# A transformer layer on 8 cores: first-stage loads and evacuation, z copies, late heads and tail put in another order

### What is the reference?

```python
def layer(x):                       # x: [2048, 2048], per core
    n = layernorm(x)
    q, k, v = (einsum('sd,hed->hse', n, W) for W in (W_Q, W_K, W_V))
    s = where(causal, -1e9, einsum('hse,hme->hsm', q, k) / sqrt(128))
    z = einsum('hsm,hme->hse', softmax(s), v)
    x = x + einsum('hse,hde->sd', z, W_O)
    g = layernorm(x)
    logits = g @ Wr.T + br
    h = einsum('nd,erd->ner', g, A)
    y = einsum('ner,eor->neo', h, B) / 64
    return x + max(softmax(logits)) * y[argmax(logits)]
```

### What was edited?

- First stage: x tile 0 is loaded in four pieces, each with its semaphore; `wvp` (first V weights) is issued when piece 2 has landed, and x tile 2 no longer waits for `wvp`; TensorE makes V of tile t-2 rather than t-1, VectorE and ScalarE copy out one tile later to match; the loads of `wqk` 2 and `wrT` come after ten more tiles' scales. ScalarE runs one small Identity at its start.
- Steps: in steps of large tiles with no other unit, the z copy comes ahead of the exponentials rather than behind them. Each GpSimd slot for `wo`, `fa` and `fb` pieces now issues two pieces, where every second did.
- Late heads: one load piece per step, z of the first tiles ahead of x; the `pv` of head 14 come one step later for seven of the eight; in the last four late odd steps `o_evac` comes ahead of `row_max`.
- Tail: the whole projection of tile 15 comes ahead of the experts of tile 13; the last three tiles' expert outputs are split three chunks and one around `experts_turn`; the last store is issued on SyncE in place of GpSimd.

```diff
-PV_B = {3: 4, 4: 7, 2: 8, 5: 11, 1: 12, 6: 15, 0: 16, 7: 18}
+PV_B = {3: 4, 4: 8, 2: 9, 5: 12, 1: 13, 6: 16, 0: 17, 7: 19}
+PV_C = {3: 4, 4: 7, 2: 8, 5: 11, 1: 12, 6: 15, 0: 16, 7: 18}
-                   for p, g in (PV_B if h in LATE else PV_A).items()))
+                   for p, g in (PV_A if h < 14 else PV_B if h == 14 else PV_C).items()))
 # TensorE, first stage
-            for t in range(NT + 1):
+            for t in range(NT + 2):
...
-                if t >= 1:
-                    pe.wait_ge(xT_ev, t)
-                    v_unit(0, t - 1)
+                if t >= 2:
+                    pe.wait_ge(xT_ev, t - 1)
+                    v_unit(0, t - 2)
 # TensorE, tail
-            for i in range(NT):
-                more = i + 2 < NT
-                if more:
-                    out_proj(i + 2, 0)
-                    out_proj(i + 2, 1)
-                    out_proj(i + 2, 2)
+            for i in range(NT - 3):
+                out_proj(i + 2, 0)
+                out_proj(i + 2, 1)
+                out_proj(i + 2, 2)
                 experts_in(i)
...
+            for dmc in range(4):
+                out_proj(NT - 1, dmc)
+            for i in range(NT - 3, NT):
+                experts_in(i)
+                experts_out(i - 1, range(3))
+                experts_turn(i)
+                experts_out(i - 1, range(3, 4))
+            experts_out(NT - 1, range(4))
 # VectorE
                 for q in range(4):
+                    if t == 0:
+                        dve.wait_ge(x_q[q], 16)
                     then_own(dve.bn_stats(bst[:, q, :], xst[:, t % 6, q*512:(q+1)*512]))
...
-                if t >= 1:
-                    xT_evac(t - 1)
+                if t >= 2:
+                    xT_evac(t - 2)
             for seq in range(256):
+                late = seq in (249, 251, 253, 255)
+                if late:
+                    o_evac(0, (seq - 249) // 2)
                 row_max(seq)
 # ScalarE
-                if t >= 2:
-                    v_evac(0, t - 2)
+                if t >= 3:
+                    v_evac(0, t - 3)
...
+                free = tile_at(seq) >= 8 and not units and seq in PV_AT
+                if free:
+                    z_evac(PV_AT[seq])
                 exps(seq)
...
-                if seq in PV_AT:
+                if seq in PV_AT and not free:
                     z_evac(PV_AT[seq])
 # GpSimd
+            pool.wait_ge(x_q[2], 16)
             pool.dma_start(out=wvp[:]..., in_=wv_d[0]).then_inc(wv_ld, 16)
...
-                            if k % 2 and pieces < 96:
+                            if pieces < 96:
                                 load_wo(pieces)
 # SyncE
-                if t == 2:
-                    sp.wait_ge(wv_ld, 16)
+                if t == 0:
+                    for q in range(4):
+                        sp.dma_start(out=xst[:, 0, q*512:(q+1)*512], ...).then_inc(x_q[q], 16)
+                    return
...
-                if 6 <= n < 14:
-                    load_fa(n - 6)
-                if 9 <= n < 13:
-                    xt_load(0, n - 9)
-                if 13 <= n < 17:
-                    load_z(0, n - 13)
-                elif 18 <= n < 22:
-                    load_z(1, n - 18)
-                elif 22 <= n < 26:
-                    xt_load(1, n - 22)
-                elif 26 <= n < 30:
-                    xt_load(2, n - 26)
+                if 5 <= n < 9:
+                    load_fa(n - 5)
+                elif 9 <= n < 13:
+                    load_z(0, n - 9)
+                elif 13 <= n < 17:
+                    xt_load(0, n - 13)
+                elif 17 <= n < 21:
+                    xt_load(1, n - 17)
+                elif 21 <= n < 25:
+                    load_z(1, n - 21)
+                elif 25 <= n < 29:
+                    load_fa(n - 21)
+                elif n == 31:
+                    for q in range(4):
+                        xt_load(2, q)
...
+            t = P3[NT - 1]
+            for q in range(4):
+                sp.wait_ge(y_ev, 4 * NT + q - 3)
+                sp.dma_start(out=out_d[t*128:(t+1)*128, 512*q:512*q+512], ...).then_inc(out_end, 16)
```

More of the change, by code:

```diff
@@ L135, in take @@
         banks[key] = len(banks) % 2
-    for t in range(NT + 1):
-        if t >= 1:
-            take(("v", 0, t - 1))
+    for t in range(NT + 2):
+        if t >= 2:
+            take(("v", 0, t - 2))
         if 5 <= t < NT and t % 2:
@@ L179, in build_program @@
         wr_ld = sem("wr_ld")
+        x_q = [sem(f"x_q{i}") for i in range(4)]
         x_ld = [sem(f"x_ld{i}") for i in range(6)]
@@ L227, in build_program @@
         y_ev = sem("y_ev")
+        out_end = sem("out_end")
         out_st = [sem(f"out_st{i}") for i in range(NXT)]
@@ L304, in build_program @@
         mv = const("mv", [128, 2, 2], F32, 16)
+        idw = const("idw", [128, 1], F32, 4)
         epsv = const("epsv", [128, 1], F32, 4)
@@ L461, in experts_turn, with experts_out @@
                 mm.then_inc(ht_mm, 1)
-            def experts_out(i):
+            def experts_out(i, chunks):
                 pe.wait_ge(ht_ev, i + 1)
@@ L467, in experts_out @@
                     pe.wait_ge(z_ev, 128)
-                for dmc in range(4):
+                for dmc in chunks:
                     if i:
@@ L509, in _ @@
             out_proj(1, 3)
-            for i in range(NT):
-                more = i + 2 < NT
-                if more:
-                    out_proj(i + 2, 0)
-                    out_proj(i + 2, 1)
-                    out_proj(i + 2, 2)
+            for i in range(NT - 3):
+                out_proj(i + 2, 0)
+                out_proj(i + 2, 1)
+                out_proj(i + 2, 2)
                 experts_in(i)
[L517 to L520, removed]
+                out_proj(i + 2, 3)
                 experts_turn(i)
-                if more and i:
-                    experts_out(i - 1)
-            experts_out(NT - 1)
+                if i:
+                    experts_out(i - 1, range(4))
+            for dmc in range(4):
[6 more added lines that the diff above has]
+            experts_out(NT - 1, range(4))
         @block.vector
@@ L534, in ln_stats @@
             def ln_stats(t):
-                dve.wait_ge(x_ld[t % 6], 16 * (t // 6 + 1))
                 if t:
+                    dve.wait_ge(x_ld[t % 6], 16 * (t // 6 + (1 if t % 6 else 0)))
                     dve.wait_ge(ln_aggr, t)
                 for q in range(4):
+                    if t == 0:
+                        dve.wait_ge(x_q[q], 16)
                     then_own(dve.bn_stats(bst[:, q, :], xst[:, t % 6, q*512:(q+1)*512]))
@@ L651, in _ @@
                     normalize(seq - 1)
-                if seq in (249, 251, 253, 255):
-                    o_evac(0, (seq - 249) // 2)
+                if late:
                     g_stats(0, (seq - 249) // 2)
@@ L660, in _ @@
             g_moments(1)
[L661 to L666, removed]
+            for t in range(NT - 3):
+                for dmc in range(3):
+                    o_evac(t + 2, dmc)
+                    g_stats(t + 2, dmc)
                 route(t)
                 h_evac(t)
[L669 to L673, removed]
+                o_evac(t + 2, 3)
+                g_stats(t + 2, 3)
+                g_moments(t + 2)
+                ht_evac(t)
                 if t:
@@ L676, in _ @@
                         y_evac(t - 1, dmc)
-                if not more:
-                    ht_evac(t)
+            for dmc in range(4):
+                o_evac(NT - 1, dmc)
+                g_stats(NT - 1, dmc)
+            g_moments(NT - 1)
+            for t in range(NT - 3, NT):
+                route(t)
+                h_evac(t)
+                y_evac(t - 1, 0)
+                y_evac(t - 1, 1)
+                ht_evac(t)
+                y_evac(t - 1, 2)
+                y_evac(t - 1, 3)
             for dmc in range(4):
@@ L735, in route_exp @@
                 act.activation(expl[:], lg[:], AF.Exp, bias=lmn[:], accum_out=sume[:]).then_inc(r_exp, 1)
-            for t in range(NT + 2):
+            act.wait_ge(c_idb, 2)
+            act.activation(idw[:], idb[:, 0:1], AF.Identity)
+            for t in range(NT + 3):
                 if t < NT:
                     ln_apply(t)
-                if t >= 2:
-                    v_evac(0, t - 2)
+                if t >= 3:
+                    v_evac(0, t - 3)
                 if 6 <= t <= NT and t % 2 == 0:
@@ L765, in _ @@
                 route_exp(t)
-                if t + 2 < NT:
+                if t < NT - 3:
                     g_apply(t + 2)
+                if t == NT - 4:
+                    g_apply(NT - 1)
         @block.gpsimd
@@ L869, in _ @@
             ln_scale(3)
-            load_first(2)
-            pool.dma_start(out=wrT[:].rearrange("p c e -> p (c e)"), in_=wr_d).then_inc(wr_ld, 16)
             for t in range(4, NT):
                 ln_scale(t)
+                if t == 10:
+                    load_first(2)
```

(24 more changed lines are left out.)

### What does the profiler show before the change?

The page is one execution under the profiler, slowest core; times in us unless marked ns, Lnnn a source line. Parts: engine busy times, 40 slices in busy tenths (PEclk is TensorE's granted clock), DMA queues, the critical chain, the costliest instruction groups (busy, mean ns, idle before and its releaser), DMA issues.

```text
span 1398.5 us, 26121 instructions; the slowest of 8 cores (1381.3 to 1398.5 us)
## 1 busy us (share of the span) xinstructions
PE 1301.5 (93%) x8256; PEld 759.3 (54%) x8256; DVE 760.2 (54%) x1600; ACT 571.6 (41%) x1217; POOL 254.7 (18%) x527
## 2 busy tenths in 40 slices
PE   2798999999999999999999998998789999999997
PEld 2564665666566466556656654665444444444443
DVE  4664546555554654564565465655465444445544
ACT  2454545555554555554455454555442101101100
POOL 2113111111111111111111111100002113323212
PEclk9899999999999999999999999999899999999999
DMA  8918979979998998999799798965976787686664
GB/s 199 301 59 117 127 109 144 128 116 122 142 133 107 142 134 109 135 138 124 109 146 128 114 139 122 136 104 104 177 147 140 133 159 150 152 155 122 140 119 136
DMA packets 395460, 189.47 MB, mean 135 GB/s; under 512 B 329632, under 2 KB 379552, under 8 KB 393152
## 3 DMA queue, kind: packets, MB, share of 16 engines
q1 hardware_dynamic: 344912, 113.69, 49.3%
q0 software_dynamic: 50416, 74.11, 33.0%
HBM read 121.18 MB, written 28.84 MB: 107 GB/s over the span
## 4 chain that ended last, share of the span: by engine, by line
PE 76%; DMA 9%; DVE 5%; issue 4%; ACT 3%; SPq 2%; POOL 1%; DVEq 0%; ACTq 0%; POOLq 0%
PE acc L373 26%; PE acc L362 13%; PE sc L435 13%; PE acc L410 7%; PE sc L393 7%; PE sc L452 4%; DMA pT<-pbig 3%; DMA gT<-gb 2%; DVE negm L563 2%; ACT pbig L722 2%; DMA wvp<-wv 2%; PE acc L472 2%; DMA xst<-x 2%; PE sc L472 2%; SPq L952 1%
## 5 line engine op out<-in xcount | busy, mean ns | idle before, releaser
L373 PE MATMUL acc<-xnT,wqk 128*128 128x512 bf16 x2048 | 463.3, 379 | 2.7 <-ACT zs L710 2.4
L563 DVE TENSOR_REDUCE negm<-sc 128x1 f32<-128x1024 f32 (+7 forms) x256 | 241.6, 985 | 206.4 <-PE sc L393 188.6
L373 PEld LDWEIGHTS acc<-xnT,wqk 128*128 128x128 bf16 x2048 | 196.0, 98 | 222.3 <-issue 5.7
L722 ACT ACTIVATE pbig<-sc,nmx 128x1024 bf16<-128x1024 f32 (+7 forms) x256 | 234.7, 923 | 101.3 <-DVE nmx L566 100.6
L362 PE MATMUL acc<-wvp,xnT 128*128 128x256 bf16 x2048 | 249.1, 276 | 0.7 <-DMA wvp<-wv 0.7
L362 PEld LDWEIGHTS acc<-wvp,xnT 128*128 128x128 bf16 x2048 | 196.6, 99 | 32.0 <-issue 5.2
L435 PE MATMUL sc<-woT,zin 128*128 128x512 bf16 x900 | 204.0, 379 | 0.0
L393 PE MATMUL sc<-kT,qT 128*128 128x512 bf16 (+3 forms) x640 | 160.8, 349 | 14.8 <-ACT pbig L722 10.9
L410 PE MATMUL acc<-pT,vs 128*128 128x256 bf16 x1024 | 135.3, 276 | 28.4 <-DMA pT<-pbig 20.9
L435 PEld LDWEIGHTS sc<-woT,zin 128*128 128x128 bf16 x900 | 87.9, 98 | 105.2
L557 DVE TENSOR_REDUCE nmx<-sc 128x1 f32<-128x256 f32 (+7 forms) x128 | 96.6, 755 | 68.4 <-PE sc L397 68.0
(11 more groups left out here) (80 smaller groups left out, 1137.8 us busy)
## 6 DMA issues: line engine op xcount, KB each, us to landing
xst<-x SPq DMA_DIRECT2D x16, 1024.0 KB, 15.7
out<-xt POOLq DMA_DIRECT2D x64, 256.0 KB, 3.2
xt<-x POOLq DMA_DIRECT2D x52, 256.0 KB, 11.7
woT<-wo POOLq DMA_DIRECT2D x64, 128.0 KB, 5.2
wqk<-wq POOLq DMA_DIRECT2D x60, 128.0 KB, 4.0
zd<-zs SPq DMA_DIRECT2D x120, 64.0 KB, 3.3
wvp<-wv POOLq DMA_DIRECT2D x56, 128.0 KB, 4.4
wqk<-wk POOLq DMA_DIRECT2D x56, 128.0 KB, 4.0
```

What stands on the lines that cost most here:

```text
L373: mm = pe.matmul(acc[b][:, 0:512], wqk[:, n % 3, dc, :], xnT[:, j, dc, :], start=(dc == 0), stop=(dc == DC-1))
L563: then_own(dve.tensor_reduce(negm[:, r, c:c+1], sc[n % 3][:, 0:min(1024, keys - 1024 * c)], axis=AX.X, op=ALU.max, negate=True))
L722: act.activation(p_rows(seq)[:, 1024*c:1024*c+w], sc[n % 3][:, 0:w], AF.Exp, bias=nmx[:, seq % 4:seq % 4 + 1], accum_out=sums[:, seq % 4, ...
```

### What were the times without the change?

| | before |
|---|---|
| time, median of 3 runs | 1396.39 us (1394.31 to 1397.61) |
| the profiled execution's own time | 1400.08 us |
| its span, slowest of 8 cores | 1398.5 us (1381.3 to 1398.5 us) |
| TensorE matmul (PE) busy | 1301.5 us, 93% |
| VectorE (DVE) busy | 760.2 us, 54% |
| ScalarE (ACT) busy | 571.6 us, 41% |
| GpSimd (POOL) busy | 254.7 us, 18% |
| chain that ended last | PE 76%, DMA 9%, DVE 5%, issue 4%, ACT 3% |

### Faster or slower?

The kernel now needs 0.55% less time.

The changed kernel took 1388.8 us (median of 7 runs) against 1397.61 us for the kernel before (7 runs); the ratio is 0.9945, 95% interval 0.9925 to 0.9964. That is 0.55%, or about 7.7 us, faster. (The medians here are over all runs; every ratio leaves out executions in which one die ran at a lower clock, which is why a median and its ratio can differ a little.)

The account below looks back on a forecast made before the run. TensorE was taken to set the end, so removed waits were booked as time: 12 (first stage) + 1 (z copies) + 6 (late heads) + 4.5 (tail) = 23.5 us off 1396.4 us, about 1373; predicted 1374 us, range 1363 to 1388 us.

Parts of the forecast that it names:

- The z copies, 1 us off: Steps: z copies ahead of lone exponentials can touch 6.4 us of TensorE's waits; 1 us was booked as gain.
- the way to a slower kernel at 34 us: Heads 0 to 9: `wo`, `fa`, `fb` pieces twice as dense make `pv` wait, about 1407 us; chance of slower 0.04.
- the late heads' rate of waits: `pv` waits of 16.4 us in 200 us, against 4.6 us in 750 us; assumed over some 450 us for the slower case.
- First stage, 12 us: Start: with x first and `wvp` following, 12 us of TensorE's 34.9 us wait for normalized tiles go.
- from there TensorE should run nearly without a stop: First stage: after `wvp` lands, estimated at 22 to 25 us, TensorE hardly waits; about two thirds of the wait stay.
- Late heads, 6 us: Late heads: fewer loads and a step more room take a third of `pv`'s 16.4 us wait for transposes.
- Tail, 4.5 us: Tail: the 4.0 us of waits for `gT` go, and the last store on SyncE takes 0.5 us off.

### Why was the prediction wrong?

Forecast were 1374 us with a range of 1363 to 1388 us, by a sum of 12 us from the first stage, 1 us from the z copies, 6 us from the last two heads and 4.5 us from the tail. Measured was a gain of about 7.7 us (1388.8 us, ratio 0.9945). The direction was right; the size was wrong.

**Main cause: two parts of the change, the z copies ahead of the exponentials (booked as 1 us off) and the denser load pieces (booked as free), turned into waits for other transfers, and heads 0 to 11 lost nearly 13 us.** Heads 0 and 1 grew from 116.3 to 124.1 us and heads 2 to 11 from 593.0 to 598.1 us (means over the cores). With the pieces single again and the load that the z copies ran into issued one step earlier, heads 0 to 11 took 702.1 us, where the kernel before took 709.3 us and the changed one 722.2 us.

- *The z copies, 1 us off.* The waits they remove were sized rightly: the waits for z copies fell from about 8.3 to 2.0 us in heads 2 to 11. What failed is the step from a removed wait to removed time. TensorE reached the V projection of the next pair of heads sooner and waited there for the last piece of `wvp`: 9.6 us, where it had been about 1 us. GpSimd issues that piece only after the first exponentials of step 2 of an even head, and before the change it landed 3.1 us after its issue, with V starting at 3.2 us. After the change it is issued no sooner and lands 3.6 us after its issue, so V started 0.5 us later than before, counted from the scores of step 2; and 2.8 us of these heads went to a lower clock, where the kernel before lost none. With the copies put back behind, the waits changed places and the time stayed (ratio 0.9933). With the load pieces of `wo`, `fa` and `fb` single again and the last two pieces of `wvp` issued one step earlier, the waits for `wvp` vanished, heads 2 to 11 fell to 585.8 us, 7.2 us below the kernel before, and the kernel took 1373.1 us (ratio 0.9835); with single pieces alone these heads took 597.5 us and the kernel 1388.0 us (0.9908). That pair of runs differs in the place of the load alone and shows it as the cause. It was not tried with the z copies behind.
- *The denser load pieces, named as the way to a slower kernel at 34 us and left out of the sum.* They are not twice as dense, as the prediction says, but a third denser: every second slot already held two, so heads 0 and 1 get 24 pieces where they had 18. They did cost, about 7 us in heads 0 and 1 of the changed kernel (117.0 us with single pieces) and 4 to 6 us in three other runs with the same pieces and first stage (121.1 to 122.6 us). On one core a transpose took 13.05 us, TensorE stood 6.98 us, and its clock fell to half meanwhile. The prediction spread the late heads' rate of waits over 450 us; the cost came in stalls at the start. It was partly paid back: heads 12 and 13, rid of the pieces, gained 5.3 us, a term that the sum lacked; 2.6 us of it went when the pieces were single again. In the kernel before, the denser pieces alone changed nothing (ratio 1.0006), so it takes the new first stage as well; why was not found.
- *First stage, 12 us: the term was three times too large; head 0 started 4.0 us earlier (115.0 to 111.0 us).* That `wvp` would land at 22 to 25 us was right (23.9 us). What failed is "from there TensorE should run nearly without a stop". V of tile 0 now stands behind the transposes of tile 2, so it began at 29.3 us on the slowest core, later than before (26.1 us); and x tiles 2 to 5 landed at 20.7, 27.6, 34.2 and 38.4 us, beside `wvp` and two `wqk` loads on the same DMA engines. The DMA share stood at 0.99 to 1.02 from 10 to 50 us: putting a full pipe in another order moved the wait, and TensorE kept 29.7 of its 34.9 us. With those `wqk` loads after x tiles 2 and 3, head 0 started at 105.5 us; that is 9.5 us off, most of the 12.
- *Late heads, 6 us: right in kind, 8.5 us measured.* With the table and the loads as before, these heads took 108.9 us instead of 104.2 us, so 4.7 us are theirs. That this is close to the 6 is in part luck: the 16.4 us were the slowest core's, over a stretch that holds much of heads 12 and 13 too (mean over the cores 9.0 us), while in the last two heads alone the mean wait for large tiles fell by three quarters, from 7.5 to 1.8 us, rather than by a third. The rest goes with 3.5 us of waits for the copies of the projection (`o_evac`), which vanish where that copy comes earlier; that was read from the traces, not tested alone.
- *Tail, 4.5 us: 2.5 us on the mean core.* The 4.0 us of waits for `gT` were those of the slowest core; the mean over the cores was 0.6 us, and the tail hardly moved (334.6 to 334.5 us). The last store was undersized instead: from the last matmul to the end it took 4.5 us after 6.9 us, where 0.5 us had been allowed for SyncE; the store was not put back on GpSimd alone.

### What carries over to other kernels?

Before booking a removed wait as time, look at what the freed engine meets next and at the slack of that transfer: here a load was issued by a step's progress and landed 0.1 us ahead of its use, so 6 us of removed waits bought nothing until its issue was moved a step forward. A load that is "off the path" still shares the DMA engines with the transposes that are on it; where it is packed denser, look for a stall at each transpose beside it, here in the first steps of head 0. Read a wait on all cores, not on the slowest alone, before it enters a sum.

### What did the runs show of the hardware?

One late transfer costs twice: TensorE stood 6.98 us, up to 137.94 us, and its granted clock read 0.50 (1.2 GHz) from 135 to 140 us and 0.61 in the next 5 us. The mean core lost 3.0 us to the lower clock in heads 0 and 1, and 2.8 us in heads 2 to 11, there mostly at waits for `wvp`; the kernel before lost none in these heads, and neither did the kernel with single pieces and the earlier `wvp` load. The Trainium skill, page "TensorE: Matmul & The Clock Gate", section "Part 1: The HAM clock gate (the "warmup" mystery)", says that TensorE runs at 1.2 GHz by default and that activity releases the full 2.4 GHz; the trace agrees, with 1.00 granted until 130 us, then 0.86, 0.50 and 0.61 in stretches of 5 us around the stall, and 1.00 again from 145 us on, when TensorE was busy.

The same program does not lose the same on every core: with denser pieces behind the new first stage, six cores took 124.3 to 127.0 us for heads 0 and 1 and two took 118.3 and 119.0 us. What decides between them stays open.
